# Key rows of one chunk by way of DRAM, values made earlier, and a new order of small steps in an attention kernel

**Trace summary.** The page is one execution under the profiler, slowest core; times in us unless marked ns, Lnnn a source line. Parts: engine busy times, 40 slices in busy tenths (PEclk is TensorE's granted clock), DMA queues, the critical chain, the costliest instruction groups (busy, mean ns, idle before and its releaser), DMA issues.

```text
span 124.1 us, 3113 instructions; the slowest of 8 cores (122.6 to 124.1 us)
## 1 busy us (share of the span) xinstructions
PE 114.1 (92%) x1155; PEld 49.9 (40%) x1155; DVE 103.4 (83%) x184; ACT 90.0 (73%) x180; POOL 39.9 (32%) x112
## 2 busy tenths in 40 slices
PE   6999998999999999998999999899999979999930
PEld 2376452566235333333333333334333424464520
DVE  4047788998799879899899999997999897859963
ACT  4036466544997899899999999899999999961030
POOL 7301906404144016885862502600570010100000
PEclk9999999999999999999999999999999999999997
DMA  3993441335789972000002130000000000000001
GB/s 85 223 293 109 128 107 46 110 92 118 129 135 167 121 138 77 0 0 5 0 1 51 34 110 5 0 0 0 5 3 0 0 5 0 5 0 0 3 0 42
DMA packets 4388, 7.28 MB, mean 59 GB/s; under 512 B 738, under 2 KB 2930, under 8 KB 4278
## 3 DMA queue, kind: packets, MB, share of 16 engines
q1 hardware_dynamic: 4374, 7.09, 26.1%
HBM read 5.65 MB, written 1.43 MB: 57 GB/s over the span
## 4 chain that ended last, share of the span: by engine, by line
PE 56%; DVE 24%; ACT 10%; issue 5%; POOL 2%; DVEq 0%; POOLq 0%; ACTq 0%
DVE pmax L938 15%; PE ps L619 15%; PE ps L602 9%; PE ps L571 8%; ACT probs L835 7%; PE ps L415 4%; PE ps L466 4%; PE ps L518 4%; PE ps L434 2%; PE ps L525 2%; PE ps L649 1%; ACT k_wide L800 1%; ACT KS L804 1%; PE ps L441 1%; PE ps L446 1%
## 5 line engine op out<-in xcount | busy, mean ns | idle before, releaser
L938 DVE TENSOR_REDUCE pmax<-ps 128x2 f32<-128x1024 f32 x64 | 74.8, 1214 | 5.8 <-PE ps L571 5.5
L835 ACT ACTIVATE probs<-ps 128x512 f32<-128x512 f32 x128 | 67.4, 609 | 3.3 <-PE ps L602 3.1
L619 PE MATMUL ps<-probs,VS 128*9 128x256 f32 x512 | 38.5, 381 | 1.7 <-ACT outT L846 1.7
L602 PE MATMUL ps<-QS,KS 51*128 51x256 bf16 x256 | 34.3, 272 | 1.2 <-ACT probs L835 0.5
L571 PE MATMUL ps<-KS,QS 51*128 51x512 bf16 x128 | 34.7, 383 | 0.5 <-ACT KS L804 0.2
L602 PEld LDWEIGHTS ps<-QS,KS 51*128 51x128 bf16 x256 | 13.7, 94 | 27.3 <-DVE pmax L938 12.9
L619 PEld LDWEIGHTS ps<-probs,VS 128*9 128x9 f32 x512 | 8.4, 88 | 15.6 <-ACT probs L835 9.3
L1196 POOL COPY QS<-mrows 3x64 bf16<-3x64 bf16 x52 | 11.9, 229 | 6.5 <-DVE mrows L952 3.9
L571 PEld LDWEIGHTS ps<-KS,QS 51*128 51x128 bf16 x128 | 10.1, 93 | 8.1 <-DVE pmax L938 3.5
L415 PE MATMUL ps<-warm 128*128 128x512 bf16 x40 | 11.6, 449 | 1.0 <-DVE warm L904 1.0
L1182 POOL TENSOR_TENSOR mparts<-negm,zeros 128x4 bf16<-128x4 f32 x7 | 1.5, 213 | 31.7 <-DVE negm L945 31.7
(11 more groups left out here) (141 smaller groups left out, 108.4 us busy)
## 6 DMA issues: line engine op xcount, KB each, us to landing
k_parts<-k_bf SPq DMA_DIRECT2D x8, 120.0 KB
late_sb<-w_late SPq DMA_DIRECT2D x1, 579.5 KB, 9.8
KS<-k_parts SPq DMA_DIRECT2D x6, 96.0 KB
KS<-k_parts SPq DMA_DIRECT2D x2, 288.0 KB
x_sb<-xT SPq DMA_DIRECT2D x2, 256.0 KB, 4.6
x_sb<-xT SPq DMA_DIRECT2D x1, 512.0 KB, 7.0
tab_sb<-tables SPq DMA_DIRECT2D x1, 512.0 KB, 12.9
KS<-k_parts SPq DMA_DIRECT2D x2, 192.0 KB
```

The lines of the kernel that those rows point to most:

```text
L602: mm = pe.matmul(bank(b)[:, half * SQ:(half + 1) * SQ], KS[rows, unit, kb * P:(kb + 1) * P], QS[rows, unit, :], start=True, stop=True)
L619: mm = pe.matmul(ps[tile * QUAD:tile * QUAD + VW, PVB, 0:SQ], VS[:, 2 * pairs + half, 2 * unit + g, :], probs[:, j % PROBS, g, half * SQ:( ...
L835: act.activation(probs[:, j % PROBS, g, :], bank(b), ACT.Exp, scale=INV_TEMP).then_inc(ring_read, 1)
L938: dve.tensor_reduce(pmax[:, unit % 2, 2 * qt:2 * qt + 2, kc], ps[:, b:b + 2, :], AX.X, ALU.max).then_inc(r_used, 1)
```

**Starting point.**

- time, median of 2 runs: 126.66 us (125.73 to 127.59)
- the profiled execution: 125.9 us, span of its slowest core 124.1 us
- spans of the 8 cores: 122.6 to 124.1 us
- TensorE busy: 114.1 us (92%), 1155 matmuls
- VectorE busy: 103.4 us (83%)
- ScalarE busy: 90.0 us (73%)
- GpSimd busy: 39.9 us (32%)
- VectorE's maxima (L938): 64, 1214 ns each; idle before them 5.8 us
- chain that ended last: PE 56%, DVE 24%, ACT 10%, issue 5%, POOL 2%

**Computes.**

```python
query = heads(ct_q @ Wu_q_w + Wu_q_b) + heads(_rope(ct_q @ Wq_r_w + Wq_r_b, cos, sin))   # ct_q = x @ Wd_q_w + Wd_q_b
key = heads(ct_kv @ Wu_k_w + Wu_k_b) + heads(_rope(x @ Wk_r_w + Wk_r_b, cos, sin))       # 16 heads of 8
value = heads(ct_kv @ Wu_v_w + Wu_v_b)
attn = softmax(einsum('bhqd,bhkd->bhqk', query, key) / scale)
out = einsum('bhqk,bhkd->bhqd', attn, value) @ Wo_w + Wo_b
x = layernorm(x + out)
xd, wd = mx_quantize(x), mx_quantize(weight)       # blocks of 32 on a six bit grid
x = layernorm(x + xd @ wd.T + bias)
```

**Patch.** Four things change. The rows of unit 1 for chunk 2 of the keys are stored from the last 16 partitions of `k_bf` to a DRAM tensor and loaded into `KS` in another order of rows (the query's selection for unit 1 is laid out the same way), and TensorE and ScalarE no longer make them; unit 1 reads chunk 3 ahead of chunk 2, so that the carried chunk is read from step 14 on. The values of chunk 3 are made in the opening, at step 13, instead of at step 18, and three zero products ahead of and behind the first exponentials' scores are left out. VectorE turns the maxima of units 1 to 5 one step later. The doubled steps are 41 and 57 instead of 35 and 55, one side piece moves from step 54 to 49, and the loads of the key rows are issued unit by unit, with waits between them from the third on and the tables' load among them.

```diff
-LOADS = (slice(0, 1), slice(1, 2), slice(2, STORED))
+LOADS = tuple(slice(u, u + 1) for u in range(STORED))
-OPENING = ((0, 0), (1, 0), (0, 1), (1, 1), (0, 2), (0, 3), (1, 2), (1, 3))
+OPENING = ((0, 0), (1, 0), (0, 1), (1, 1), (0, 2), (0, 3), (1, 3), (1, 2))
+CARRIED = (2,)
-DOUBLE = (35, 55)
+DOUBLE = (41, 57)
-OPENING_SIDE = (... ("value", 1), ("keys", (1, 2)), ("second", 0), ("keys", (1, 3)), ("value", 2))
-SIDE = {18: ("value", 3), 21: ("turn", ROT), 23: ("turn", TURN), 27: ("turn", LATENT), 54: ("turned_query", 0)}
+OPENING_SIDE = (... ("value", 1), ("keys", (1, 3)), ("second", 0), ("value", 2), ("value", 3))
+SIDE = {21: ("turn", ROT), 23: ("turn", TURN), 27: ("turn", LATENT), 49: ("turned_query", 0)}
...
+                def carried_store(c):
+                    own = k_bf[P - 2 * HD:P]
+                    for first_term, terms in RUNS:
+                        sp.dma_start(u_parts[:, first_term:first_term + terms, chunk(c)],
+                                     own[:, 0:terms, chunk(c)]).then_inc(u_stored[c], 16)
+                def carried_load(c):
+                    sp.wait_ge(u_stored[c], 16 * len(RUNS))
+                    for g in range(2):
+                        sp.dma_start(KS[term_rows(g, 0, len(TERMS_K)), 1, chunk(c)],
+                                     u_parts[g * HD:(g + 1) * HD, :, chunk(c)].rearrange("d t s -> (d t) s")).then_inc(
+                                         u_loaded[c], 16)
...
-                for c in range(1, NC):
-                    sp.wait_ge(k_part[c], NPART)
-                    stored(c)
+                sp.wait_ge(k_part[1], NPART)
+                stored(1)
+                sp.wait_ge(k_part[2], NPART)
+                carried_store(2)
+                stored(2)
+                sp.wait_ge(k_part[3], NPART)
+                stored(3)
+                carried_load(2)
                 sp.wait_ge(k_stored, 16 * 2 * NC)
                 for n, units in enumerate(LOADS):
+                    if n >= 2:
+                        sp.wait_ge(k_loaded[n - 2], 16 * 2 * len(RUNS))
+                    if n == 3:
+                        sp.dma_start(tab_sb[:], tables).then_inc(tab_loaded, 16)
                     for g in range(2):
                         load(g, k_parts, units, KS[:, QUICK + units.start:QUICK + units.stop, :], k_loaded[n])
-                sp.dma_start(tab_sb[:], tables).then_inc(tab_loaded, 16)
+                sp.wait_ge(k_loaded[STORED - 2], 16 * 2 * len(RUNS))
...
+                    if unit == 1 and kc in CARRIED and qt == 0:
+                        pe.wait_ge(u_ones_set, 2)
+                        pe.wait_ge(u_loaded[kc], 16 * 2)
+                    elif unit < QUICK and qt == 0 and t:
-                    if unit < QUICK and qt == 0 and t:
                         pe.wait_ge(ring_read, slots_before("keys", (unit, kc)))
...
                     elif i == 10:
-                        side("keys", (1, 2))
+                        side("keys", (1, 3))
                     elif i == 11:
                         side("second", 0)
                     elif i == 12:
-                        side("keys", (1, 3))
+                        side("value", 2)
                     elif i == 13:
-                        side("value", 2)
+                        side("value", 3)
...
-                    if j == 0:
-                        pe.wait_ge(k_part[2], NPART)
-                        for _ in range(2):
-                            zero_product(PVB)
...
-                    if j == 0:
-                        zero_product(PVB)
...
-                        if i == last_max(unit) + 1:
+                        if i == last_max(unit) + (2 if 1 <= unit <= 5 else 1):
                             turn_max(unit)
...
+                for g in range(2):
+                    pool.memset(KS[max_rows(g), 1, chunk(CARRIED[0])], 1.0).then_inc(u_ones_set, 1)
+                pool.wait_ge(u_ones_set, 2)
...
+                rows = row, g * HALF + NPART + d * len(TERMS_K) + t
                 for u in range(QUICK):
                     for which, part in enumerate(parts):
-                        sel[QUICK_ROWS.start + u * 2 * HD + g * HD + d, which, u, part, row] = 1
+                        sel[QUICK_ROWS.start + u * 2 * HD + g * HD + d, which, u, part, rows[u]] = 1
```

More of the change, by code:

```diff
@@ L114 @@
 QUANT_STEPS = 12
-OPENING_SIDE = (("keys", (1, 0)), ("query", 1), ("keys", (0, 1)), ("keys", (1, 1)), ("keys", (0, 2)), ("value", 0),
-                ("keys", (0, 3)), ("value", 1), ("keys", (1, 2)), ("second", 0), ("keys", (1, 3)), ("value", 2))
-SIDE = {18: ("value", 3), 21: ("turn", ROT), 23: ("turn", TURN), 27: ("turn", LATENT), 54: ("turned_query", 0)}
+OPENING_SIDE = (("keys", (1, 0)), ("query", 1), ("keys", (0, 1)), ("keys", (1, 1)), ("keys", (0, 2)), ("value", 0), ("keys", (0, 3)), ("value", 1), ("keys", (1, 3)), ("second", 0), ("value", 2), ("value", 3))
+SIDE = {21: ("turn", ROT), 23: ("turn", TURN), 27: ("turn", LATENT), 49: ("turned_query", 0)}
 def max_at(t):
@@ L186, in build @@
     q_parts = nc.dram_tensor("q_parts", (2, NPART, MAIN // 2, SQ), BF16, kind="Internal").ap()
+    u_parts = nc.dram_tensor("u_parts", (2 * HD, len(TERMS_K), S), BF16, kind="Internal").ap()
     t_parts = nc.dram_tensor("t_parts", (2, NPART, HD, S), BF16, kind="Internal").ap()
@@ L276, in build @@
         q_loaded, t_loaded = sem("q_loaded"), sem("t_loaded")
+        u_stored, u_loaded = [[sem(f"{n}{c}") for c in range(NC)] for n in ("u_stored", "u_loaded")]
+        u_ones_set = sem("u_ones_set")
         r_full, r_used, neg_ready, m_split = sem("r_full"), sem("r_used"), sem("neg_ready"), sem("m_split")
```

**Estimate beforehand.** The prediction took waits running through TensorE, without slack, and VectorE in turns as the bound. VectorE's returned idle time, 0.4 us of the first wait and the rest but half of one, made about 1.5 us: 125.2 us, between 123.9 and 126.7.

**Effect.** The kernel now needs 1.2% less time.

The kernel after takes 124.9 us (median of 11 runs, 124.44 to 125.05) beside 126.0 us of the kernel before on the same chip (125.73 to 127.7). The ratio is 0.9883, with a 95% interval of 0.9843 to 0.9923: a gain of 1.2%, clear of noise and under 2%. The ratio is one of means (124.84 beside 126.32 us; the run of 127.7 us counts as a slow one and is left out), and the means are 1.5 us apart while the medians are 1.1 us apart: of the ten runs of the kernel before seven took 125.73 to 126.66 us and three 127.5 to 127.7 us, and no run of the kernel after took over 125.05 us. The profiled execution took 124.99 us, the span of its slowest core is 123.2 us.

What follows compares the result with a forecast made beforehand.

Steps and rivals of the forecast that it cites:

- TensorE saves about 1.6 us: Opening and first exponentials: removing three selection products (0.79 us) and three zero products (about 0.8) saves TensorE about 1.6 us.
- The values only move: Chunk 3's values (1.09 us) move from step 18 to step 13, with no saving counted for TensorE.
- VectorE gives back its waits: VectorE's idle waits on TensorE and on GpSimd's split ahead of a transposition give back about 1.5 us.
- the first wait: VectorE's wait of 0.71 us on TensorE, of which 0.4 us was counted as given back.
- The second: VectorE's wait of 0.43 us on TensorE, at 42.9 us, listed among the idle time to give back.
- the third: VectorE's wait of 0.46 us on TensorE, at 51 us, listed among the idle time to give back.
- The two on GpSimd's split: VectorE's waits of 0.24 and 0.21 us ahead of a transposition, which turning one step later should hide.
- The doubled steps, counted as nothing: The doubled steps move a 1.1 us block of exponentials; steps behind the last maximum stay the same, so nothing was counted.
- The late stretch cuts the saving: The stretch from 79 to 91 us, TensorE's own, may cut what saving reaches the end; no size given.
- The transfers: Five small transfers added; carried rows asked for near 24.3 us, there near 27 to 28, read after 31.
- The strongest way to the other side: The queue falls behind, carried rows or unit 2's keys land 3 to 4 us late, steps 14 to 16 wait: about 129.5 us.

**Why the prediction was right in its sum and wrong in its parts.**

The forecast was 125.2 us from 126.66, a gain of 1.5 us. Measured were 124.9 us beside 126.0, 1.1 us less by the medians. The ratio of 0.9883 (0.9843 to 0.9923) is one of means, which are 1.5 us apart because the kernel before has some runs of 127.5 us and the kernel after none. In the traces, which show no such long run, the last unit's maximum comes 0.98 us earlier. That the sum came so near is in part luck: its largest term gave next to nothing, others gave less than was counted, and waits that the forecast didn't list gave a quarter of a microsecond.

**The main cause** is two moves of work in time. Turning the maxima of units 1 to 5 a step later is the larger: with this alone put back the last unit's maximum came 0.57 us later (82.86 beside 82.29 us from the first maximum), and the ratio went to 0.9938 (0.9904 to 0.9972). Making the last values in the opening instead of at step 18 is the other: with them at step 18 again the last unit's maximum came 0.21 us later (82.64 beside 82.43 us, with the zero products in both kernels), and the move also let the three zero products go, worth 0.14 us more. With both undone the ratio was 0.9921 (0.9886 to 0.9956). By its times alone this kernel is not told from the one with the whole change; its trace tells it. Along one row of kernels the last unit's maximum falls from 83.27 us to 82.64 with the new order alone, stays at 82.64 with the carried rows, the new loads and the new order of the chunks, and falls to 82.43 with the values moved and to 82.29 with the zero products out.

**"TensorE saves about 1.6 us": right as work, wrong as time.** This is the step that failed. The prediction added three selection products (0.79 us) and three zero products (0.8 us), since the chain of waits ran through TensorE there without a gap. The next limit lay close behind: GpSimd had placed the first maxima at 31.64 us, just behind the start of the zero products at 31.5 us, and ScalarE's exponentials followed in the chain at 32.45 us. Once this work is out, the first exponentials wait for something else: the placed maxima, and then ScalarE's two evacuations of values, which free the banks. The first exponential started 19.58 us behind the first maximum, and 19.46 us before the change. With the key rows made on the chip again the kernel took 0.9884 of before, the same as with the whole change; the carry by way of DRAM is worth nothing here. The zero products are worth 0.14 us of the 0.8: so much later the last unit's maximum came with them put back.

**"The values only move": the term that the prediction left at nothing was one of those that paid.** At step 18 they stood in TensorE's way for 1.09 us (one stretch of 1.09 us in the chain) and took 0.59 us of ScalarE between exponentials; in the opening most of that falls into waits, though ScalarE's second evacuation now stands ahead of the first exponential, which starts at 19.58 us instead of 19.16 without it. They do a second service there. With the values back at step 18 and no zero products, TensorE stood idle 0.88 us ahead of the first exponentials' scores, on the slowest core its granted clock read 0.58 and 0.57 in the two stretches from 34 to 38 us, and the kernel took 1.0071 (1.0034 to 1.0109) of before. One core of that execution kept the clock at 1.00 and was 1.42 us faster from the first unit's maximum to the third. The prediction named no such risk. With the zero products added to that kernel the clock read 1.00 and the ratio was 0.9921; with the values at step 13 it read 1.00 without them.

The Trainium skill, on the page "TensorE: Matmul & The Clock Gate", section "What's actually happening", says that a gate lets either half of the pulses or all of them through, depending on how busy the array has been. The trace agrees with the two levels: the two single microseconds from 35 to 37 us, within the lowered stretch, read 0.50 (1.2 of 2.4 GHz), and those from 33 to 34 and from 38 to 39 us 1.00.

**"VectorE gives back its waits": right in kind, most sizes wrong.** The waits told for VectorE from 31 us to the last unit's maximum went from 3.87 to 2.93 us, and these 0.94 us are nearly all of the 0.98 that were gained. Of the first wait, 0.71 us, 0.4 was counted, and it became 0.55 and 0.18 us, so that it gave nothing. The second went from 0.43 to 0.18 us, the third stayed (0.46 to 0.44). The two on GpSimd's split, 0.24 and 0.21 us, went in full, as forecast. Two later waits on TensorE that the forecast didn't list, 0.46 and 0.62 us, became 0.37 and twice 0.23 us. So 1.5 us were counted, and the listed waits gave 0.70. With the turning put back four waits on the split came back, 0.92 us in all, and cost 0.57 us at the last unit's maximum; the first of them, 0.24 us, cost 0.34 us at the third unit, since TensorE's banks and ScalarE's next input hang on the maximum behind the turning, and TensorE then stood 0.51 us and ScalarE 0.58 us.

**The doubled steps, counted as nothing: right.** With 35 and 55 put back the fifth unit's maximum came 0.62 us later and the last one 0.01 us later (ratio 0.9896, 0.9855 to 0.9937). What a doubled step costs VectorE at one place it gives back at the next.

**The late stretch cuts the saving: right.** Of 1.47 us at the seventh unit 0.98 were left at the last. (The 1.41 us at the fifth unit hold 0.62 us that are only the doubled step's later place.) The lighter opening is hit hardest: with the doubled steps, the turning and the side piece put back the kernel gained 0.29 us up to the seventh unit, and at the last one nothing (ratio 0.9978, 0.9954 to 1.0002); a wait of 0.20 us on TensorE ahead of one of the last unit's maxima is new there. The kernel before with these three changed alone kept 0.63 us (0.9964, 0.9928 to 1.0). The two parts give 0.98 us together and 0.63 apart, and the third unit shows one reason: there the new order alone gains nothing, as a wait of 0.42 us on TensorE comes up behind the wait that is gone, the lighter opening alone gains 0.29 us, and both gain 0.63 us.

**The transfers: right.** The key rows of the carried chunk were asked for at 24.31 us, landed near 27 us and were read after 31 us. The strongest way to the other side, a late queue, did not come.

**What to carry to other kernels.**

Where a chain runs through one engine without a gap, the work taken out of it is worth only what the next-latest releaser allows: look for the event that comes second (here the placed maxima and ScalarE's evacuations, ready at nearly the same moment) before adding up removed work. A wait on a helper engine ahead of a small instruction is worth looking at when other engines wait for what stands behind that instruction (here one of 0.24 us cost 0.34 us at the third unit); moving the small instruction one step later cost nothing here, where its result is needed only steps later. Filler products and pieces of real work that stood in a known wait of TensorE also held its clock here: before taking one out, see what keeps the engine busy there afterwards.

**What the runs showed of the hardware that I had not expected.**

A short hole came ahead of a fall of the clock. With 1.11 and 1.51 us of work in two successive stretches of 2 us (30 to 34 us), the longest single wait being 0.88 us, the granted clock read 0.58 and 0.57 in the next two on core 7, although TensorE was busy all of that time; with 1.65 and 1.76 us of work, in the kernel with the zero products, it stayed at 1.00. What the engine did doesn't settle it alone: core 3 of the same execution, counted from its own first maximum, had the same 1.12 and 1.51 us of work and the same wait of 0.88 us (28.6 to 32.6 us), and kept 1.00, while the seven others fell.
